# A vision tower on one core: GpSimd's weight additions ordered behind VectorE's scalings

### What is the reference?

```python
def spectral_conv(x, w1, w2):
    b, c, h, w = x.shape
    x_ft = jnp.fft.rfft2(x)
    out_ft = jnp.zeros((b, w1.shape[1], h, w // 2 + 1), dtype=x_ft.dtype)
    out_ft = out_ft.at[:, :, :M1, :M2].set(jnp.einsum('bixy,ioxy->boxy', x_ft[:, :, :M1, :M2], w1))
    out_ft = out_ft.at[:, :, -M1:, :M2].set(jnp.einsum('bixy,ioxy->boxy', x_ft[:, :, -M1:, :M2], w2))
    return jnp.fft.irfft2(out_ft, s=(h, w))
h = layer_norm(x @ fc0_w + fc0_b, ln0_g, ln0_b)
h = jnp.transpose(h, (0, 3, 1, 2))
for i in range(LAYERS):
    w1 = w1r[i] + 1j * w1i[i]
    w2 = w2r[i] + 1j * w2i[i]
    x1 = spectral_conv(h, w1, w2)
    x2 = jnp.einsum('bchw,oc->bohw', h, conv_w[i]) + conv_b[i][None, :, None, None]
    h = x1 + x2
    h = jnp.transpose(h, (0, 2, 3, 1))
    h = layer_norm(h, ln_g[i], ln_b[i])
    if i < LAYERS - 1:
        h = gelu(h)
    h = jnp.transpose(h, (0, 3, 1, 2))
```

### Which lines change?

`add_weights` gets the quad's number and one more wait: the first addition waits until `xhat_done` is 8n+2, the second until it is 8n+4.

```diff
-            def add_weights(l, rnd, slot, second):
+            def add_weights(n, l, rnd, slot, second):
+
                 o0, done = rnd * OCH % CH, l * ROUNDS + rnd
+                then(pool, "xhat_done", 8 * n + 2 + 2 * second)
                 then(pool, "w_scaled", 3 * done + 2 + second)
                 view, rev = weight_views(slot, slice(o0, o0 + OCH))
                 nc.gpsimd.tensor_tensor(view, view, rev, ALU.add).then_inc(s["w_added"], 1)
@@
                     for second in range(2):
-                        add_weights(ph, q - 8, slots[second], second)
+                        add_weights(n, ph, q - 8, slots[second], second)
```

### What did one profiled run look like?

How to read it: one execution, slowest core, us unless ns; L and a number is a source line. 1 busy time by engine, 2 the same in 40 slices (tenths; PEclk the granted TensorE clock), 3 DMA queues, 4 the chain that set the end, 5 groups by cost and what they waited for, 6 DMA issues and landing times.

```text
span 5506.6 us, 134680 instructions
## 1 busy us (share of the span) xinstructions
PE 5007.4 (91%) x43556; PEld 2894.5 (53%) x43556; DVE 3901.0 (71%) x7702; ACT 3872.3 (70%) x6261; POOL 901.5 (16%) x1359
## 2 busy tenths in 40 slices
PE   5888889999999999999999999999999999768777
PEld 2444457666767666777666744433333333334333
DVE  4877889888989888999888955545545545444454
ACT  5888877888767888777888766677777777523333
POOL 0133221333121343212333110000000000000000
PEclk9988999999999999999999999999999999878888
DMA  1334467667776676777676732311111111000000
GB/s 62 135 131 140 152 196 238 231 223 237 240 235 230 226 232 229 241 249 236 220 234 227 250 109 72 71 51 49 54 49 51 52 47 53 14 4 4 8 8 4
DMA packets 222593, 756.32 MB, mean 137 GB/s; under 512 B 74033, under 2 KB 113202, under 8 KB 156730
## 3 DMA queue, kind: packets, MB, share of 16 engines
q1 hardware_dynamic: 175162, 632.45, 33.5%
q0 software_dynamic: 47104, 119.60, 8.8%
HBM read 397.49 MB, written 354.42 MB: 137 GB/s over the span
## 4 chain that ended last, share of the span: by engine, by line
PE 58%; DVE 15%; ACT 13%; issue 10%; DMA 1%; ACTq 1%; SPq 1%; DVEq 1%; POOL 0%; POOLq 0%
PE ps_t L1028 8%; PE ps_y L922 8%; PE ps_t L934 5%; PE ps_f L922 4%; PE ps_f L1013 4%; PE ps_y L914 4%; PE ps_t L943 3%; ACT big L1172 3%; DVE big L1345 3%; ACT big L1188 3%; PE ps_t L1037 2%; DVE big L1333 2%; PE ps_s L899 2%; PE ps_y L998 2%; ACT big L1181 2%
## 5 line engine op out<-in xcount | busy, mean ns | idle before, releaser
L1352 DVE TENSOR_REDUCE big<-big 128x16 f32<-128x512 f32 x1280 | 843.7, 672 | 607.8 <-ACT big L1172 604.8
L1345 DVE TENSOR_TENSOR big<-big 128x512 f32<-128x512 f32 x1280 | 937.5, 763 | 33.7 <-DVE big L1374 18.8
L1172 ACT ACTIVATE big<-ps_y 128x512 f32<-128x512 f32 x892 | 545.8, 612 | 469.4 <-PE ps_y L922 415.5
L1188 ACT ACTIVATE big<-ps_t,g_now 128x512 f32<-128x512 f32 x1024 | 818.3, 799 | 15.1 <-PE ps_t L934 14.8
L934 PE MATMUL ps_t<-ident,big 128*128 128x128 f32 x5120 | 800.7, 280 | 29.7 <-DVE big L1345 26.5
L922 PEld LDWEIGHTS ps_y<-conv_now,big 128*128 128x128 f32 x5088 | 616.9, 191 | 362.8 <-issue 362.8
L1181 ACT ACTIVATE big<-ps_t 128x512 f32<-128x512 f32 x1024 | 629.2, 614 | 170.5 <-PE ps_s L959 105.1
L934 PEld LDWEIGHTS ps_t<-ident,big 128*128 128x128 f32 x5120 | 579.9, 143 | 265.9 <-issue 219.3
L922 PE MATMUL ps_y<-conv_now,big 128*128 128x128 f32 x5088 | 717.5, 284 | 0.0
L943 PE MATMUL ps_t<-ident,big 128*128 128x128 f32 x4096 | 638.7, 279 | 86.5 <-ACT big L1181 82.4
L943 PEld LDWEIGHTS ps_t<-ident,big 128*128 128x128 f32 x4096 | 473.5, 143 | 235.9 <-issue 136.6
(11 more groups left out here) (197 smaller groups left out, 7625.2 us busy)
## 6 DMA issues: line engine op xcount, KB each, us to landing
hstore<-big SPq DMA_DIRECT2D x256, 1024.0 KB, 4.0
big<-hstore SPq DMA_DIRECT2D x256, 1024.0 KB, 5.3
xmodes<-x_out SPq DMA_DIRECT2D x128, 312.0 KB, 4.4
y_kt<-ymodes SPq DMA_DIRECT2D x512, 78.0 KB
ymodes<-y_st POOLq DMA_DIRECT2D x192, 144.0 KB, 5.7
ymodes<-y_st POOLq DMA_DIRECT2D x64, 192.0 KB, 5.4
mix_room<-xmodes POOLq DMA_DIRECT2D x32, 336.0 KB, 7.1
mix_room<-xmodes POOLq DMA_DIRECT2D x64, 168.0 KB, 9.0
```

What stands on the lines that cost most here:

```text
L1172: af(y_sq[wh], of[:, wh, :], ACT.Square).then_inc(s["sq_done"], 1)
L1188: af(h_new[k // 2][:, at:at + 512], ps_t1[:, :], ACT.Identity if kind == "stem" else ACT.Gelu, bias=g_now[:, 1:2], scale=g_now[:, 0:1]).th ...
L1345: v_.tensor_tensor(groups(y_sb[2 * k + wh]), groups(y_sb[2 * k + wh]), rstd[:, k // 2, at:at + 16].unsqueeze(2).to_broadcast([128, 16, 32] ...
L1352: v_.tensor_reduce(ss[:, k // 2, at:at + 16], groups(y_sq[wh]), AX.X, ALU.add).then_inc(s["ss_done"], 1)
```

### How long did it take before?

| | |
|---|---|
| median of three runs | 5512.81 us (5504.41 to 5517.73) |
| profiled execution, its own time | 5508.32 us |
| its span | 5506.6 us |
| busy share of the span | PE 91%, VectorE 71%, ScalarE 70%, GpSimd 16% |
| VectorE L1345 (the scaling), 1280 times | 937.5 us busy, mean 763 ns, shortest 648, median 683, longest 2355 |
| GpSimd L794 (the addition), 128 times | 244.4 us busy, mean 1909 ns |

### What was expected?

The prediction took ScalarE to bound the layers and the pair of scalings to be on the stem's path. From 5512.8 us it took 11 us (stem), 5 us (clock) and 0 (layers): 5497 us, between 5472 and 5514 us.

### What happened to the run time?

The edit hardly moved the run time (-0.42%).

The changed kernel takes 5486.8 us (median of 6 runs, 5483.96 to 5488.68), the kernel before 5506.85 us beside it (6 runs, 5504.41 to 5517.73). The ratio is 0.9958, with a 95% interval of 0.9948 to 0.9969: some 20 us, 0.4%, faster. The profiled execution has a span of 5487.0 us.

The account below looks back on a forecast made before the run.

Parts of the forecast that it names:

- The collision goes away and does not come back elsewhere: In 64 quads: the pair of scalings returns from 2.93 to 1.28 us, the addition following under a transpose and reductions, unstretched.
- In the layers it is worth nothing, because ScalarE runs without a gap: In the 48 layer quads: VectorE would only wait 2.55 us for ScalarE instead of 0.90; counted 48 x 0.
- In the stem 0.7 us a quad directly and 0.3 us by the clock: In 16 stem quads: shorter waits behind the pair give 11 us, less time at TensorE's half clock 5 us more.
- The second addition's wait adds nothing in the layers, and 3.7 us later weights in the stem are a small risk: Layers: scalings end before the second addition starts. Stem: weights 2 us late a quad would give 5534 us; slower, chance 0.05.

### Why was the prediction right, and in which steps it was wrong?

The main cause: GpSimd's first addition of a quad no longer runs against VectorE's pair of scalings, so the pair takes 1.29 us instead of 2.93 us. With the wait on the first addition alone the kernel took 5485.3 us against 5514.4 (ratio 0.9947), as much as with both (ratio 0.9958, intervals overlapping); with the wait on the second addition alone it took 5513.5 us (ratio 1.0001). Where the time came from, by the traces: about 17 us from the stem's 16 quads, some 11 of them because TensorE was granted its full clock for more of the time, and about 5 us from the layers.

**The forecast as a whole** was 16 us faster than 5512.8 us, so 5497 us, with a range of 5472 to 5514; measured were 5486.8 us, 20 us below the 5506.85 us of the kernel before beside it. The side was right. Two terms of the sum were too small, and one within the stem too large.

**The collision goes away and does not come back elsewhere: right, but for one spot.** The pair is back at 1.29 us in a layer, and the transpose and reductions that now run over the addition are not stretched (1.24 and 0.65 us). In the stem the first addition, now later, partly meets the next scaling, which takes 1.07 us instead of 0.68. The Trainium skill, SBUF — State Buffer, section "Who interferes with whom", says that a VectorE instruction with two inputs in SBUF contends with a GpSimd instruction that reads SBUF, and that tensor_reduce never does. The traces here agree: the scaling, with both inputs in SBUF, is stretched by 1.64 us a pair, the reduction not at all.

**"In the layers it is worth nothing, because ScalarE runs without a gap": wrong, 5 to 6 us.** ScalarE did wait, for so short a time that its lines name no idle time. In the kernel before its scaling of `w2_raw` was followed by the next square 0.81 us later, after the change 0.66 us later. Before, from the timeline:

```profile
1330.60 0.87 ACT L1214 ACTIVATE w_raw<-w_raw,c_sign 128x576 f32<-128x576 f32 x1
...
1331.41 0.60 ACT L1172 ACTIVATE big<-ps_f 128x512 f32<-128x512 f32 x1
```

After:

```profile
1315.95 0.86 ACT L1216 ACTIVATE w_raw<-w_raw,c_sign 128x576 f32<-128x576 f32 x1
...
1316.61 0.68 ACT L1174 ACTIVATE big<-ps_f 128x512 f32<-128x512 f32 x1
```

That square reads what TensorE makes in `ps_f`, and TensorE had waited for VectorE's transpose, which stood behind the long pair. Before:

```profile
1329.24 0.97 PE L899 MATMUL ps_s<-y_kt,c_inw 64*128 64x416 f32 x4 [0.16 <-DVE big L1333]
```

After there is no such wait (the window starts here 14.64 us earlier, so 1314.36 answers to 1329.00):

```profile
1314.36 0.97 PE L901 MATMUL ps_s<-y_kt,c_inw 64*128 64x416 f32 x4
```

The 1.64 us of VectorE became 0.24 us on TensorE, 0.15 us on ScalarE and 0.12 us a quad in the end. The path is read from these lines of one quad; that the layers gain is borne out by the traces of eight kernels (before, after, and six with one wait, with waits in some stages or with extra work for TensorE). The 30 traced quads of the first two layers sum to 730.9 to 731.9 us in the five kernels that keep the collision there and to 727.3 to 727.8 us in the three that don't; the 15 of the third layer to 366.1 to 367.1 us in four that keep it and 364.4 to 364.8 us in four that don't.

**"In the stem 0.7 us a quad directly and 0.3 us by the clock": the sum was right, the two sizes were the wrong way round.** Measured are 1.04 us a quad. At full clock a quad took 22.45 us with the collision and 22.13 us without, in kernels that gave TensorE extra work: 0.32 us is the collision itself, 5 us in all. Taking TensorE's wait of 0.72 us away saved less than that, since its next work waits 0.26 us for ScalarE instead. The rest, 0.7 us a quad and 11 us in all, goes by the clock: in the traces, the 15 quads stood 363.7 - 15 x 22.48 = 26.5 us above their length at full clock before, and 348.1 - 15 x 22.13 = 16.2 us after. That this is the clock, and not another cost of the collision, was shown by giving TensorE useless work in its gaps: the kernel before, with its collisions of 2.87 us untouched, went from 5514.4 to 5483.4 us, and 12 of 15 quads to the full clock, at 22.45 us. With only the product of the input with `fc0_w` repeated, which left the wait of 0.73 us for the scaling in place, it took 5499.8 us. Why the clock falls in one quad and not in the next stays open. The Trainium skill, TensorE: Matmul & The Clock Gate, section "What's actually happening", calls the throttled state the default one that activity releases; the traces agree, as the added matmuls raised the granted clock from 0.86 in 9 of 15 quads to 1.00 in 12 of 15.

**"The second addition's wait adds nothing in the layers, and 3.7 us later weights in the stem are a small risk": right.** The kernel with that wait alone is at a ratio of 1.0001 (0.9992 to 1.0010). In the stem the loads have room: the last of the eight is issued at 337.98 us after the change and lands some 2.1 to 2.3 us later, and ScalarE's next sign copy, which reads them, starts at 343.56 us.

### What carries over to other kernels?

When GpSimd and VectorE share data in SBUF, look for instructions of VectorE whose longest time is far over the median (here 2355 ns against 683), and order GpSimd's work, which had time to spare here, behind them and under VectorE's reductions or its reads of PSUM, which it did not stretch here. Value the time saved by who waits for it: of 97 us of VectorE time 20 reached the end. Where TensorE's granted clock is under 1.00 in a stage, a gap can cost more than its length (here 1.04 us a quad for a wait of 0.72 us), and a gap filled with idle repeats may be worth more than the collision itself. When one edit is to act in one stage only, check in the trace that it does: a test for a Python integer held in the third layer as well as in the stem.

### What did the runs show of the hardware that was not expected?

- Repeating the product of the input with `fc0_w` (1.13 us) and four transposes (0.5 us) in each of 16 stem quads, work that nobody needs, made the kernel before 31 us faster, because TensorE stayed at 2.4 GHz in 12 of the 15 traced quads. With the change, the repeated product alone gave some 15 us more: 5470.5 us, against 5485.3 us for the kernel with the first wait alone, timed beside it; by the traces the stem's 15 quads went from 348.1 to 333.0 us.
- With the repeated product, a wait of some 0.7 us went with a falling clock but did not decide it alone. The kernel before had it, and the clock fell in 13 of 15 quads: behind the wait in 11, ahead of it in 2. It stayed full in 2 that had waits of 0.69 and 0.70 us. The changed kernel had no such wait there, with the same gaps of 0.67 and 0.74 us ahead, and its clock fell in 1 of 15. A fallen clock made the matmuls behind it take 1.62 and 1.98 us in place of 1.13 and 1.14 us.
- The changed kernel's stem settled into a cycle of five quads (24.2, 24.1, 22.4, 23.1, 22.1 us at clocks 0.86, 0.86, 0.92, 0.93, 1.00), though TensorE does the same work in every quad.
